# Multi-hot embedding means: the last movie row sums without a late accumulator, and a tail of ten pieces

## The edit

The last 30 movie chunks are cut into 10 pieces instead of 12, five slots as before: 7, 5, 4 and 3, 3 and 2 and 2, 2 and 1 and 1 chunks (before 6, 6, 4 and 3, 2 and 2 and 2 and 1, four of 1). Three of their chunks are summed on TensorE directly instead of five. The late accumulator is gone: all movie additions go into `running_movie`. The narrow sums now take the direct chunks before the last nine pieces only, and end with the last of these; `packed` is copied once the units up to there are multiplied. The three blocks of `running_movie` are summed by quarter, each after its last addition: block 2 after the fourth of the last nine pieces, block 1 after the seventh, block 0 ahead of the products of the last unit.

```diff
-             for slot in (((3, 3),), ((3, 1, -2),), ((3, -1), (3,)), ((1, -1), (2,), (1, -1), (1,)),
-                          ((1,), (1,), (1,), (1,)))]
+             for slot in (((3, 3, -1),), ((3, 2),), ((3, -1), (3,)), ((2, -1), (2,), (2,)), ((2,), (1,), (1,)))]
...
-N_LATE = 6
+N_LATE = 9
...
-            ADDS.append((_i, "late" if _i >= LATE_FROM else _p.chunks[_c], _c, _n))
+            ADDS.append((_i, _p.chunks[_c], _c, _n))
...
+LAST_NARROW = max(d for d in DIRECT if d[0] < LATE_FROM)
...
+def adds_until_block(b):
+    return max(k + 1 for k, (i, name, c, n) in enumerate(ADDS) if name == "movie" and n > b)
...
-SUM_AFTER = {"person": piece_units("person"), "company": piece_units("company"), "movie": UNITS_TO[LATE_FROM - 1]}
-PACK_BEFORE = FIRST_UNIT[LATE_FROM + 1]
+SUM_AFTER = {"person": piece_units("person"), "company": piece_units("company")}
+NARROW_UNTIL = UNITS_TO[LATE_FROM - 1]
+PACK_BEFORE = FIRST_UNIT[LATE_FROM + 2]
 CONVERT_AFTER = UNITS_TO[LATE_FROM + 2]
+CLOSE_AFTER = {UNITS_TO[LATE_FROM + 3]: 2, UNITS_TO[LATE_FROM + 6]: 1}
...
                 if u == PACK_BEFORE:
-                    act.wait_ge(narrow_summed, 1)
+                    act.wait_ge(products, NARROW_UNTIL)
                     nc.scalar.copy(packed[:], narrow_ps).then_inc(packed_copied, 1)
...
+            def sum_movie_by_quarter(idx, closes=False):
+                opens = "movie by quarter" not in opened
+                opened.add("movie by quarter")
+                return sum_by_quarter(movie_sum_ps, idx, ones[:, 0:1], opens=opens, closes=closes)
...
+                    if u + 1 == len(UNITS):
+                        pe.wait_ge(summed, adds_until_block(0))
+                        sum_movie_by_quarter(block_of("movie", 0), closes=True).then_inc(row_sums, 1)
                     for b in range(n):
                         name = PIECES[i].chunks[c + b]
                         last = embed(name, weights(i, c + b), idx[:, b * BATCH:(b + 1) * BATCH],
...
                             if i >= LATE_FROM:
-                                last = sum_by_quarter(movie_sum_ps, rows, ones[:, 0:1], opens=True)
+                                last = sum_movie_by_quarter(rows)
                             elif name == "movie":
-                                last = sum_narrow(ones, rows)
+                                last = sum_narrow(ones, rows, stop=(i, c + b) == LAST_NARROW)
...
-                if u + 1 == SUM_AFTER["movie"]:
-                    pe.wait_ge(summed, adds_until("movie"))
-                    for b in range(BLOCKS):
-                        last = sum_narrow(ones, block_of("movie", b), stop=(b == BLOCKS - 1))
-                    last.then_inc(narrow_summed, 1)
+                if u + 1 in CLOSE_AFTER:
+                    b = CLOSE_AFTER[u + 1]
+                    pe.wait_ge(summed, adds_until_block(b))
+                    sum_movie_by_quarter(block_of("movie", b))
...
-            pe.wait_ge(summed, adds_until("late"))
-            sum_by_quarter(movie_sum_ps, running["late"][:], ones[:, 0:1], closes=True).then_inc(row_sums, 1)
```

More of the change, by code:

```diff
@@ L132, in piece_units @@
     return UNITS_TO[max(i for i, p in enumerate(PIECES) if name in p.chunks)]
-SUM_AFTER = {"person": piece_units("person"), "company": piece_units("company"), "movie": UNITS_TO[LATE_FROM - 1]}
-PACK_BEFORE = FIRST_UNIT[LATE_FROM + 1]
+def adds_until_block(b):
[3 more added lines that the diff above has]
+PACK_BEFORE = FIRST_UNIT[LATE_FROM + 2]
 CONVERT_AFTER = UNITS_TO[LATE_FROM + 2]
+CLOSE_AFTER = {UNITS_TO[LATE_FROM + 3]: 2, UNITS_TO[LATE_FROM + 6]: 1}
+assert adds_until_block(2) <= ADDS_TO[LATE_FROM + 2] and adds_until_block(1) <= ADDS_TO[LATE_FROM + 6]
 FINISH_AFTER = {"category": 6, "person": adds_until("person") + 3, "company": adds_until("company") + 3}
@@ L158, in build @@
         running = {name: sb(f"running_{name}", [P, BLOCKS * BATCH]) for name in BIG}
-        running["late"] = sb("running_late", [P, BATCH])
         ones = sb("ones", [P, FACTORS])
@@ L189, in build @@
         summed = sem("summed")
-        narrow_summed = sem("narrow_summed")
         packed_copied = sem("packed_copied")
@@ L252, in _ @@
             nc.gpsimd.memset(decade_rows[0:A_DECADE, :], 0.0).then_inc(masks_set, 1)
-            for name in ("company", "movie", "late"):
+            for name in ("company", "movie"):
                 nc.gpsimd.memset(running[name][:], 0.0).then_inc(cleared, 1)
@@ L311, in _ @@
                 else:
-                    if name in ("company", "movie", "late"):
-                        dve.wait_ge(cleared, 1 + ("company", "movie", "late").index(name))
+                    if name in ("company", "movie"):
+                        dve.wait_ge(cleared, 1 + ("company", "movie").index(name))
                     dve.wait_ge(summed, k)
```

## The program it belongs to

```python
B = 512; LF = 64
N_DEC, N_MOV, N_CAT, N_PER, N_COM = (12, 7500, 32, 12500, 2500)
decades = _norm_rows(d @ W_dec, sum(d, axis=1))
movies = m @ W_mov
decades = _norm_rows(decades, sum(m, axis=1))     # a row sum of 0 divides by 1
categories = _norm_rows(c @ W_cat, sum(c, axis=1))
persons = _norm_rows(p @ W_per, sum(p, axis=1))
companies = _norm_rows(q @ W_com, sum(q, axis=1))
return concatenate([decades, movies, categories, persons, companies], axis=1)
```

## Baseline

| | |
|---|---|
| time, median of 3 runs | 134.39 us (134.39 to 134.45) |
| profiled execution | 134.43 us, span 132.6 us |
| PE, DVE, ACT busy | 109.5, 89.5, 87.7 us |
| DMA, mean over the span | 398 GB/s, 52.81 MB |
| mean granted TensorE clock | 0.974 |
| additions into `running_late` (DVE) | 6, 692 ns each |
| sums by quarter of one block (PE, in the chain of waits) | 0.41 to 0.44 us |

### One profiled run, no edit

How to read it: one execution, slowest core, us unless ns; L and a number is a source line. 1 busy time by engine, 2 the same in 40 slices (tenths; PEclk the granted TensorE clock), 3 DMA queues, 4 the chain that set the end, 5 groups by cost and what they waited for, 6 DMA issues and landing times.

```text
span 132.6 us, 2463 instructions
## 1 busy us (share of the span) xinstructions
PE 109.5 (83%) x1050; PEld 66.4 (50%) x1050; DVE 89.5 (67%) x71; ACT 87.7 (66%) x95; POOL 4.2 (3%) x18
## 2 busy tenths in 40 slices
PE   0089999009999994994995899999999999699990
PEld 0057566005665652562563466666666546355670
DVE  0207190049999927935962999969999989888842
ACT  3286190039919928954982999959569598798660
POOL 7500000000000000000000000000000000000000
PEclk9999999965899999999999999999999999999999
DMA  4999998999989899998989999999999999999912
GB/s 125 407 433 423 434 516 356 500 389 434 456 367 516 356 489 400 434 450 367 523 356 417 439 417 419 431 439 406 439 428 421 418 425 414 409 411 399 349 39 79
DMA packets 4650, 52.81 MB, mean 398 GB/s; under 512 B 528, under 2 KB 1168, under 8 KB 2464
## 3 DMA queue, kind: packets, MB, share of 16 engines
q1 hardware_dynamic: 4496, 52.53, 94.1%
q10 hardware_dynamic: 144, 0.13, 0.3%
HBM read 52.01 MB, written 0.66 MB: 397 GB/s over the span
## 4 chain that ended last, share of the span: by engine, by line
DMA 52%; PE 41%; ACT 2%; SPq 2%; DVE 1%; issue 1%; ACTq 0%
DMA ring<-x_piece 52%; PE emb_ps_person L338 19%; PE emb_ps_movie L338 9%; PE sum_ps_person L338 5%; PE emb_ps_company L338 4%; ACT floats L273 2%; PE narrow_ps L361 2%; SPq L221 1%; PE sum_ps_company L338 1%; PE decade_ps L350 1%; DVE result_decade L329 0%; SPq L232 0%; SPq L231 0%; PE decade_ps L433 0%; DVE inverse L293 0%
## 5 line engine op out<-in xcount | busy, mean ns | idle before, releaser
L273 ACT CAST floats<-ring 128x1024 f32<-128x1024 int32 (+1 forms) x90 | 84.4, 1014 | 38.6 <-DMA ring<-x_piece 36.6
L338 PE MATMUL emb_ps_person<-floats,ring 128*64 128x256 f32 x388 | 49.3, 407 | 18.8 <-ACT floats L273 18.8
L316 DVE TENSOR_TENSOR running_person<-running_person,ring 128x1536 f32<-128x1536 f32 (+1 forms) x24 | 41.1, 1714 | 27.3 <-DMA ring<-x_piece 25.5
L338 PEld LDWEIGHTS emb_ps_person<-floats,ring 128*64 128x64 f32 x388 | 28.0, 145 | 37.9 <-ACT floats L273 17.9
L338 PE MATMUL emb_ps_movie<-floats,ring 128*64 128x256 f32 x232 | 28.0, 385 | 1.2 <-ACT floats L273 1.2
L316 DVE TENSOR_TENSOR running_movie<-running_movie,ring 128x1536 f32<-128x1536 f32 (+2 forms) x15 | 23.7, 1581 | 2.8 <-DMA ring<-x_piece 1.5
L338 PEld LDWEIGHTS emb_ps_movie<-floats,ring 128*64 128x64 f32 x232 | 15.3, 136 | 10.9 <-ACT floats L273 3.7
L338 PE MATMUL sum_ps_person<-floats,ones 128*64 128x256 f32 (+1 forms) x100 | 13.2, 379 | 0.0
L316 DVE TENSOR_TENSOR running_company<-running_company,ring 128x1536 f32<-128x1536 f32 x5 | 8.8, 1758 | 0.6
L338 PEld LDWEIGHTS sum_ps_person<-floats,ones 128*64 128x64 f32 (+1 forms) x100 | 7.3, 138 | 3.7 <-issue 0.2
L338 PE MATMUL emb_ps_company<-floats,ring 128*64 128x256 f32 x76 | 8.9, 379 | 0.0
(11 more groups left out here) (60 smaller groups left out, 28.9 us busy)
## 6 DMA issues: line engine op xcount, KB each, us to landing
ring<-x_piece SPq DMA_DIRECT2D x5, 4608.0 KB, 25.2
ring<-x_piece SPq DMA_DIRECT2D x7, 2304.0 KB, 17.3
ring<-x_piece SPq DMA_DIRECT2D x3, 1152.0 KB, 8.5
ring<-x_piece SPq DMA_DIRECT2D x2, 1728.0 KB, 21.8
ring<-x_piece SPq DMA_DIRECT2D x3, 576.0 KB, 18.7
ring<-x_piece SPq DMA_DIRECT2D x5, 288.0 KB, 17.9
ring<-x_piece SPq DMA_DIRECT2D x1, 864.0 KB, 21.3
mixed<-x_mixed SPq DMA_DIRECT2D x1, 640.0 KB, 6.5
```

What stands on the lines that cost most here:

```text
L273: nc.scalar.copy(unit_floats(u)[:, 0:n * BATCH], indices(i, c, n)).then_inc(converted, 1)
L316: nc.vector.tensor_tensor(total, total, indices(i, c, n), ALU.add).then_inc(summed, 1)
L338: last = nc.tensor.matmul(ps[h * FACTORS:(h + 1) * FACTORS, :], w, idx[:, h * HALF:(h + 1) * HALF], start=start, stop=stop)
```

## On the chip

About level: a run takes 0.44% less time than it did.

The changed kernel takes 133.78 us (median of 6 runs, 133.63 to 134.07), the kernel before 134.39 us beside it: a ratio of 0.9956, with a 95% interval of 0.9943 to 0.9969. So it is faster, by 0.6 us. The forecast was 1.2 us. The profiled execution took 133.77 us, with a span of 132.0 us (132.6 before).

What follows compares the result with a forecast made beforehand. The prediction took the stream of pieces, then TensorE behind it, to bound the last 13 us, with the decade path setting the end; with both store paths nearly level, 134.39 - 1.2 = 133.2 us, between 132.7 and 134.0.

Steps and rivals of the forecast that it cites:

- the order of the last sum: At the end on TensorE: the last sum by quarter, about 0.44 us, moves from behind the last products to ahead of them.
- a wait of ScalarE: Its wait for three narrow block sums moves to long before the tail; last cast ends at about 127.2 instead of 127.82.
- TensorE busy throughout at the end: In the window 126 to 128, behind the stream of pieces; the last products end at about 129.0 before the change.
- VectorE's last addition: In the tail: ends at about 127.5, as before, set by the landing; TensorE then ends the sum by quarter at 128.2.
- Two level paths: At the end: decade store out at about 129.3, movie store at about 129.1, nearly level; the end comes 1.2 us earlier.
- The warned-of way to a slower kernel: Larger pieces land later, TensorE stands at two new waits; movie store 1.3 us later, end at 134.9; slower 0.07.

## Afterwards

### Why the prediction was half right

The direction was right, the size was not: the change brought 0.6 us (134.39 to 133.78) where 1.2 was forecast. Of the two reasons that the forecast gave, the order of the last sum and a wait of ScalarE, neither is needed for the gain, and the direct sums that leave TensorE have no term in it. That the time fell as forecast is in part luck.

**The main cause of the gain is that TensorE no longer lags behind the stream in the tail.** In the kernel before it worked without a break to 129.44, and the last of its weight loads that had to wait for a cast ran at 116.53. A sum that it does in that stretch delays the end. With two of the directly summed chunks given to VectorE and nothing else altered, the kernel before took 133.75 us against 134.33 (ratio 0.9956, the same as for the whole change): 0.57 us of narrow sums off, the decade store 0.68 us earlier, of which 0.13 is a piece that landed earlier in that execution and 0.55 is left for the sums. The changed kernel has three direct chunks in its tail instead of five, and its TensorE stands waiting for casts between pieces, the last time at 125.91:

```profile
PEld emb_ps_movie L345 <- ACT floats L280: 1.7, 4, 0.6
```

That is its list of waits from 114 on (us in total, times, longest). The prediction saw TensorE busy throughout at the end and did not follow that back to its start; it took the busy stretch for a short one behind the stream.

**The step on the order of the last sum named the wrong cause.** It held that 0.44 us goes because the last sum by quarter moves ahead of the last products. With that sum put back behind the products the changed kernel took 133.74 us, so nothing of the gain went; with the order alone on the kernel before it took 134.20 us, a ratio of 0.9991 at the edge of no change. Ahead of the products the sum only trades one path for the other: the decade store comes earlier, the movie store later, and the two then lie so close that the end gives 0.26 us back.

**The step on ScalarE's wait read a follower as a holder.** The forecast held that ScalarE's copy of the packed sums waits for TensorE's narrow sums and holds up the last casts. In the changed kernel the copy and the casts behind it did move early (the copy to 118.22 from 124.96), and the last cast ended at 126.90 (127.2 forecast). But in the kernel before ScalarE waited there for TensorE, which was behind anyway: with two direct chunks fewer that copy still stands behind the same sums, the wait before it shrank from 1.17 to 0.63 us by itself, and the gain was the same. The removal of this wait alone was not run.

**VectorE's last addition was forecast too early.** The landing of the last piece was said to set it, at about 127.5, as in the kernel before. But there, too, it was a queue: six additions of 0.69 us ran in a row, 0.13 us apart, from 122.69 to 127.51. In the changed kernel the last addition ended at 127.77, since the additions of the last three pieces follow one another from 124.90: 1.22, 0.69 and 0.69 us with gaps of 0.13. TensorE had nothing left to do by 127.89 and began the last sum at 127.92, and that took 0.65 us in the chain, where a sum right behind other work took 0.44. So the sum ended at 128.56 instead of 128.2, and the decade store went out at 129.65, 0.35 us later than the 129.3 forecast; the movie store went out at 129.48, 0.38 us later than its 129.1. It is not all to be had by a faster VectorE: with one chunk of the last slot's first piece summed on TensorE instead, the last addition ended at 127.05, TensorE's own work took its place, and only 0.13 us was gained between the cast of that piece and the decade store.

**Two level paths were taken for the best case, and cost 0.26 us.** The prediction brought both stores to nearly the same moment (129.1 and 129.3) and priced the end at 2.1 us behind the later one, from a profile in which they went out 1.06 us apart. At 0.17 us apart the decade store took 2.0 us to land instead of 1.7, and the end came 2.35 us behind it. With the movie store left out that was 2.1 us again, and the kernel took 133.55 us. The Trainium skill says in "DMA: Bandwidth & Descriptors", section "Issuing engines are not separate DMA queues", that transfers issued by different engines run on the same 16 DMA engines and interleave. These landing times (2.0 us beside the other store, 1.7 us without it) agree.

The two misses add up: 0.35 us for the late decade store and 0.26 us for its landing are the 0.6 us between the forecast and the measurement.

The warned-of way to a slower kernel, with TensorE held by larger pieces and new waits and the movie store 1.3 us later, did not come about: the waits are there, but short, and the movie store is within 0.03 us of its old place. Its figure of 134.9 us does not follow from its own terms either: a movie store 1.3 us later than 129.45 is 0.24 us behind the old decade store, and at the same 2.1 us to the end that gives 134.6.

Left open: how much of the changed kernel's own gain comes from its fewer direct chunks and how much from the new places of the sums and the cut into ten pieces. These were not run apart; that the fewer chunks alone are enough for a gain of this size is shown, that they are the only way is not.

### What to carry to other kernels

Before pricing a step near the end, follow the last engine back to its last wait. If it has run without a break since long before, the end is its backlog: work taken off in that stretch can be worth nearly its full length (0.55 of 0.57 us here), and the order of its last items is worth little. Work for a second engine is free only as far as that engine's own queue behind the last landings allows. When two paths end in stores, making them level is not the best case: price what the stores cost each other (0.26 us here).

### What was not expected of the hardware

Two stores of 128 KB each, issued 0.17 us apart from two queues, land in 1.8 and 2.0 us, and in 1.7 us each when they are 1.07 us apart; a transfer at the end has no fixed price.

In the profiled execution of the changed kernel the granted clock was 0.50, the lower of the two levels (1.2 GHz), from 16 to 24 us, and in that of the kernel before it was at that level around 30 us, in parts that the change does not touch. Before it fell TensorE was counted busy throughout in the one (8 to 14 us), and in the other it had done nothing from 24 to 28 us. It made no difference to the end: the chain of waits of both passes through the same cast at 72.2 us, which waits for the stream.

```profile
72.17 1.05 ACT floats L280
```
